# Operands of three small-row matmuls padded with zeros to 128 rows in a graph network kernel

## The chip, the cores and the metric

The kernel runs on one core of a Trainium2 chip. The metric is the device time of one execution in microseconds (us). In the profile PE is TensorE (its matmuls), PEld its weight loads, DVE is VectorE, ACT ScalarE, POOL GpSimd, and SP the engine that issues most transfers; a name with a q (SPq) is an engine's issuing part.

## The reference

Four graph layers run over 6250 nodes of 128 features and 106250 edges sorted by destination, with a layer norm after each: a graph convolution, a gated layer, an attention layer with batch norms, and a relational attention layer with edge types, edge times and a hyperbolic distance. The change touches two places. The first prepares the last layer's decay, a small network on an edge's weight and type:

```python
dec_in = jnp.concatenate([edge_time[:, None], et], axis=-1)
decay_raw = jnp.tanh(jax.nn.relu(dec_in @ Wd1 + bd1) @ Wd2 + bd2)
```

The second is the per-edge part of the last layer, its queries with a type row and its keys with a time row (32 features):

```python
q_dst = Q[dst] + rel_q[edge_type].reshape(-1, H, DH)
k_src = K[src] + rel_k[edge_type].reshape(-1, H, DH)
k_src = k_src + (time_emb @ Wt + bt).reshape(-1, H, DH)
euclid = jnp.sum(q_dst * k_src, axis=-1) / np.float32(np.sqrt(DH))
man_dist = jnp.linalg.norm(m[src] - m[dst], axis=-1)[:, None]
```

## The kernel before

Edges are padded to 208 units of 512 (`UNIT`), four blocks of 128 (`K4`). Every edge stage is a loop of visits, about one for each unit; a hardware loop runs over turns of 8 visits (`TV`), and most buffers have four slots (`R`, `slot(b)`). In a visit b of unit u POOL issues four indirect transfers that gather source rows (`gather_unit`, line 1126), SP issues the plain loads, PE multiplies, DVE and ACT work on the results. Each engine runs its own program in the order written; they meet only at semaphores. `nth(i, b)` counts how often a slot has been used, `past(i, b, k)` names the slot of k visits ago.

The edge stages in order of time are `edges_gcn` (l0), `edges_gated_out`, `edges_gated_in`, `edges_attention`, `edges_relational` (l3) and `edges_weighted`. Two of them are changed.

**`edges_gcn`.** A visit has on PE one decay matmul of 12 rows (line 1335: `wd1` by `tb`, 512 columns, bf16), four sums of 128x128 fp32 over the gathered messages (line 1340, `msg` by `hot`), and four matmuls 128 x 8 (line 1345). An fp32 matmul stands in the trace as two records.

**`edges_relational`.** A visit has on PE, in this order: `key_sums`, four fp32 matmuls of 35 rows (line 2091: 32 time features, the bias row and two type rows, `te` by `wk`, into `kadd`), and `hand_out`, which for each of four blocks k runs three bf16 matmuls of 128 rows and 256 columns (line 2082: `pt` by `slab`, spreading the destination's query and hyperbolic rows) and one of 6 rows and 128 columns (line 2083: `tb` by `wq`, the type's query row). PE may begin `hand_out` of b once DVE has finished visit b - 2 (`used`), since `q` has two buffers. DVE's `meet` runs lines 2028 (needs `q` and the gathered rows), 2031, 747 (the next `pt`), 2035, 2037, 2039, 2041 and 2044; ACT squares (line 2064) and stores the value rows (line 2065). POOL gathers visit b + 4 into `ks` when DVE has used the slot and ACT's store from it has landed.

Each of the two loops has a block ahead of it in which POOL clears tiles and SP and DVE prepare the small weights; a block ends when every engine has reached its end, so the loop starts with the last of them.

Of the kernel before, what the change touches and what calls it, by code (L numbers as in the profile page):

```python
# [6 lines left out]
P = 128  # L7
D = 128
# [5 lines left out]
UNIT = P * K4  # L14
# [6 lines left out]
R = 4  # L21
# [5 lines left out]
TE = 35  # L27
TB = 15
WB = 12
# [17 lines left out]
BF16 = mybir.dt.bfloat16  # L47
# [41 lines left out]
def rolling(eng, last):  # L89


    yield 0, False
    with eng.Fori(1, last) as i:
        yield i, False
    yield last, True
# [109 lines left out]
def split(eng, steps, x, hi, mid, lo):  # L205

    steps.done(eng.tensor_copy(hi, x))
    steps.settle()
    steps.done(eng.tensor_tensor(x, x, hi, ALU.subtract))
    steps.settle()  # L210
    steps.done(eng.tensor_copy(mid, x))
    steps.settle()
    steps.done(eng.tensor_tensor(x, x, mid, ALU.subtract))
    steps.settle()
    steps.done(eng.tensor_copy(lo, x))
# [965 lines left out]
def edges_gcn(net, hs, acc, dec_rows):  # L1181
# [3 lines left out]
    n = net.scope("l0_")  # L1185
    with n:
        idx = n.sb("idx", [P, TV, K4], I32)
        msg = n.sb("msg", [P, R, K4, D])
        hot = n.sb("hot", [P, R, K4, P])
        tb = n.sb("tb", [WB, R, UNIT], BF16)  # L1190
        w3 = n.sb("w3", [3, P])
        cut3 = n.sb("cut3", [3, 3, P], BF16)
        wd1 = n.sb("wd1", [WB, P], BF16)
        wd2 = n.sb("wd2", [P, H])
        hid = n.sb("hid", [P, UNIT])
        dec = n.sb("dec", [P, NU * K4, H])
# [4 lines left out]
        hot_in, summed, sums_free, tb_in, hid_in = (n.sems(s, R) for s in ("hot_in", "summed", "sums_free", "tb_in", "hid_in"))  # L1201
        idx_in = n.sems("idx_in", TV)
        zeroed, loaded, cut, placed, relu, pd_in, dec_in, dec_out, blanked, order = (n.sem(x) for x in (
            "zeroed", "loaded", "cut", "placed", "relu", "pd_in", "dec_in", "dec_out", "blanked", "order"))
        got = n.gather_sems("got", R)
        with nc.Block() as block:
            @block.gpsimd
            def _(eng):
                for w in (w3, wd2, wd1):
                    eng.memset(w[:, :], 0.0).then_inc(zeroed, 1)  # L1210
                eng.memset(blank[:, :, :], 0.0)

            @block.sync
            def _(eng):
                eng.wait_ge(zeroed, 3)
                eng.dma_start(w3[0:1, 0:HID], dram["L3_gnn_Wd1"][0:1, :]).then_inc(loaded, 16)
                eng.dma_start(w3[2:3, 0:HID], dram["L3_gnn_Wd1"][1:2, :]).then_inc(loaded, 16)
                eng.dma_start(w3[1:2, 0:HID], dram["L3_gnn_bd1"].rearrange("(o d) -> o d", o=1)).then_inc(loaded, 16)
                eng.dma_start(w3[1:2, HID:HID + 1], dram["one"].rearrange("(o d) -> o d", o=1)).then_inc(loaded, 16)
                eng.dma_start(wd2[0:HID, :], dram["L3_gnn_Wd2"]).then_inc(loaded, 16)  # L1220
                eng.dma_start(wd2[HID:HID + 1, :], dram["L3_gnn_bd2"].rearrange("(o d) -> o d", o=1)).then_inc(loaded, 16)
                eng.wait_ge(cut, 1 + SPLIT_STEPS)

                rows = [(0, 0), (0, 1), (0, 2), (0, 0), (0, 1), (0, 0)]
                rows += [(1, c) for c in range(3)] + [(2, c) for c in range(3)]
                for to, (of, c) in enumerate(rows):
                    eng.dma_start(wd1[to:to + 1, :], cut3[of:of + 1, c, :]).then_inc(placed, 16)
                eng.wait_ge(placed, 16 * WB)

            @block.vector  # L1230
            def _(eng):
                eng.wait_ge(loaded, 16 * 6)
                steps = Steps(eng, cut)
                steps.done(eng.tensor_scalar(w3[:, :], w3[:, :], net.type_scale[0:3, 0:1], None, ALU.mult))
                steps.settle()
                split(eng, steps, w3[:, :], cut3[:, 0, :], cut3[:, 1, :], cut3[:, 2, :])

        with nc.Block() as block:
            @block.sync
            def _(eng):  # L1240
                first_sources(net, eng, idx, idx_in)
                for i, final in rolling(eng, last_turn(net, eng)):
                    units = look_up_units(net, eng, i, TV if final else TV + AHEAD)
                    for b in range(TV):
                        s = slot(b)
                        load_sources(net, eng, i, b, units, final, idx, idx_in, got)
                        eng.wait_ge(hid_in[s], nth(i, b))
                        mark(eng, net.marks)
                        eng.dma_start(tb[:, s, :], net.parts[0:WB, bass.ds(units[b] * UNIT, UNIT)]).then_inc(tb_in[s], 16)
                eng.wait_ge(dec_in, turn_count(net, eng) * TV)  # L1250
                mark(eng, net.marks)
                eng.dma_start(dec_rows, dec[:, :, :].rearrange("p t h -> p (t h)")).then_inc(dec_out, 16)
                eng.wait_ge(dec_out, 16)
                eng.wait_ge(blanked, 16 * (NB + 1))
# [682 lines left out]
def edges_relational(net, kvm, q3_parts, m_parts, met, v_rows):  # L1937
# [3 lines left out]
    n = net.scope("l3_")  # L1941
    with n:
# [3 lines left out]
        places = n.sb("places", [P, R, UNIT], BF16)  # L1946
        pt = n.sb("pt", [P, R, UNIT], BF16)
        slab = n.sb("slab", [P, R, 3, 2 * D], BF16)
        te = n.sb("te", [TE, R, UNIT])
        tb = n.sb("tb", [6, R, UNIT], BF16)  # L1950
        wk = n.sb("wk", [TE, D])
        rel = n.sb("rel", [2, D])
        cut2 = n.sb("cut2", [2, 3, D], BF16)
        wq = n.sb("wq", [6, D], BF16)
        within = n.sb("within", [P, K4])
        new = n.sb("new", [P, K4, H + 1])
        q = [n.ps(f"q{b}", [P, K4, 2 * D]) for b in range(2)]
# [2 lines left out]
        places_in, slab_in, pt_in, q_in, te_in, v_out, used, squared, keyed = (n.sems(x, R) for x in (  # L1960
            "places_in", "slab_in", "pt_in", "q_in", "te_in", "v_out", "used", "squared", "keyed"))
        idx_in = n.sems("idx_in", TV)
        zeroed, loaded, cut, placed, dve, k_in = (n.sem(x) for x in ("zeroed", "loaded", "cut", "placed", "dve", "k_in"))
        marks = net.marks
        PER = 5
        with nc.Block() as block:
            @block.gpsimd
            def _(eng):
                eng.memset(met[:, :, :], 0.0).then_inc(zeroed, 1)

            @block.sync
            def _(eng):
                eng.dma_start(wk[0:32, :], dram["L3_gnn_Wt"]).then_inc(loaded, 16)
                eng.dma_start(wk[32:33, :], dram["L3_gnn_bt"].rearrange("(o d) -> o d", o=1)).then_inc(loaded, 16)
                for t in range(2):
                    eng.dma_start(wk[34 - t:35 - t, :], dram["L3_gnn_rel_k"][t:t + 1, :]).then_inc(loaded, 16)
                eng.dma_start(rel[:, :], dram["L3_gnn_rel_q"]).then_inc(loaded, 16)
                eng.wait_ge(cut, SPLIT_STEPS)
                for c in range(3):
                    eng.dma_start(wq[c:c + 1, :], cut2[1:2, c, :]).then_inc(placed, 16)  # L1980
                    eng.dma_start(wq[3 + c:4 + c, :], cut2[0:1, c, :]).then_inc(placed, 16)
                eng.wait_ge(placed, 16 * 6)

            @block.vector
            def _(eng):
                eng.wait_ge(loaded, 16 * 5)
                steps = Steps(eng, cut)
                split(eng, steps, rel[:, :], cut2[:, 0, :], cut2[:, 1, :], cut2[:, 2, :])

        with nc.Block() as block:  # L1990
            @block.sync
            def _(eng):
                first_sources(net, eng, idx, idx_in)
                for i, final in rolling(eng, last_turn(net, eng)):
                    units, bases = look_up_units(net, eng, i, TV if final else TV + AHEAD), look_up_bases(net, eng, i)
                    for b in range(TV):
                        load_sources(net, eng, i, b, units, final, idx, idx_in, got)
                        s, unit, at = slot(b), units[b], bases[b]
                        load_places(net, eng, i, b, places, places_in, pt_in)
                        eng.wait_ge(q_in[s], nth(i, b))  # L2000
                        mark(eng, marks)
                        eng.dma_start(slab[:, s, :, 0:D], q3_parts[bass.ds(at, P), :].rearrange("p (c d) -> p c d", d=D)).then_inc(slab_in[s], 16)
                        eng.dma_start(slab[:, s, :, D:2 * D], m_parts[bass.ds(at, P), :].rearrange("p (c d) -> p c d", d=D)).then_inc(slab_in[s], 16)
                        eng.dma_start(te[0:33, s, :], dram["te"][:, bass.ds(unit * UNIT, UNIT)]).then_inc(te_in[s], 16)
                        eng.dma_start(te[33:35, s, :], net.type_rows[:, bass.ds(unit * UNIT, UNIT)]).then_inc(te_in[s], 16)
                        eng.dma_start(tb[:, s, :], net.parts[TB - 6:TB, bass.ds(unit * UNIT, UNIT)]).then_inc(te_in[s], 16)

            @block.gpsimd
            def _(eng):
# [664 lines left out]
```

## Time and profile before

| | |
|---|---|
| median of 3 runs | 7813.6 us (7812.06 to 7823.24) |
| the profiled execution's own time | 7809.48 us |
| its span, first to last instruction | 7807.8 us |
| PE busy | 4721.5 us (60%) |
| DVE busy | 4481.7 us (57%) |
| POOL busy | 4507.1 us (58%) |
| mean granted TensorE clock | 0.657 of full speed |

The engines' totals lie close together because the edge stages have different limits, so the stages have to be read one at a time. The granted clock is given as a share of 2.4 GHz: 0.50 is a stretch spent wholly at 1.2 GHz, 1.00 one wholly at 2.4 GHz, and what lies between is a mixture of the two.

### The profile page before, as it was taken

How to read it: one execution, taken by the hardware profiler on the slowest of the kernel's cores; microseconds unless marked ns; L12 is line 12 of the kernel's file. 1: busy time of each engine (PE TensorE's matmuls, PEld its weight loads, DVE VectorE, ACT ScalarE, POOL GpSimd, SP SyncE). 2: the span in 40 equal slices, each digit the busy share in tenths (PEclk: the TensorE clock that was granted, in tenths of full speed). 3: DMA queues.
4: the chain of work that ended last, by engine and by line, in shares of the span. 5: the costliest groups of instructions: out<-in, count | busy, mean ns of one | idle time of the engine just before them, and what ended most of it. 6: DMA issues, size and time to landing. Idle time of an engine off the chain costs nothing. (4 is left out here: it accounts for less than half of the span.)

```text
span 7807.8 us, 117490 instructions
## 1 busy us (share of the span) xinstructions
PE 4721.5 (60%) x26407; PEld 3515.9 (45%) x26407; DVE 4481.7 (57%) x13238; ACT 665.0 (9%) x1645; POOL 4507.1 (58%) x4785
## 2 busy tenths in 40 slices
PE   1367777622222245555546666673799999509965
PEld 0256666512222244455525555531455555307744
DVE  7733333352233245555557777757566666649967
ACT  0011111100000000000010000012011111101122
POOL 0067777657777767777727777710566666205631
PEclk9955555555555567777768888876555555559977
DMA  1032222235555545555525555512888898504420
GB/s 60 18 113 53 52 52 52 64 110 150 149 149 149 140 139 159 153 161 156 158 89 150 148 150 149 148 43 89 225 247 250 247 249 248 134 6 120 123 52 12
DMA packets 954095, 998.71 MB, mean 128 GB/s; under 512 B 402155, under 2 KB 715699, under 8 KB 953579
## 3 DMA queue, kind: packets, MB, share of 16 engines
q1 hardware_dynamic: 663683, 490.72, 23.8%
q0 software_dynamic: 173296, 438.96, 19.5%
q10 hardware_dynamic: 117024, 68.06, 2.8%
q14 instruction: 67, 0.55, 0.0%
q8 instruction: 25, 0.41, 0.0%
HBM read 816.09 MB, written 181.12 MB: 128 GB/s over the span
## 5 line engine op out<-in xcount | busy, mean ns | idle before, releaser
L1156 DVE TENSOR_SCALAR l_hot<-iota,rel 128x128 f32<-128x128 f32 x3328 | 773.2, 300 | 875.8 <-PE l_sums L1340 675.4
L1126 POOL DMA_INDIRECT l_ks<-kvm,l_idx x832 | 787.6, 947 | 441.0 <-issue 327.4
L1126 POOL DMA_INDIRECT l_msg<-hs,l_idx x832 | 845.6, 1016 | 291.9 <-issue 215.2
L1126 POOL DMA_INDIRECT l_xs<-x,l_idx x832 | 808.9, 972 | 348.7 <-issue 223.8
L1126 POOL DMA_INDIRECT l_kvs<-kv,l_idx x832 | 804.9, 967 | 283.3 <-issue 224.9
L801 POOL DMA_INDIRECT sorted_rows<-l_rows,l_to_i x832 | 806.9, 970 | 267.0 <-issue 223.1
L851 PE MATMUL l_q<-l_slab,l_pt 128*128 128x128 bf16 x2496 | 303.7, 311 | 771.4 <-DVE l_pt L747 765.0
L997 PE MATMUL l_backs<-l_low,l_back 128*128 128x128 f32 x2080 | 400.8, 352 | 561.1 <-DVE l_low L962 558.8
L2082 PE MATMUL l_q<-l_slab,l_pt 128*128 128x256 bf16 x2496 | 682.4, 412 | 0.0
L851 PEld LDWEIGHTS l_q<-l_slab,l_pt 128*128 128x128 bf16 x2496 | 249.0, 144 | 826.2 <-DVE l_pt L747 537.0
L997 PEld LDWEIGHTS l_backs<-l_low,l_back 128*128 128x128 f32 x2080 | 340.8, 249 | 618.0 <-DVE l_low L962 615.9
L1340 PE MATMUL l_sums<-l_hot,l_msg 128*128 128x128 f32 x1664 | 427.4, 439 | 236.4 <-DMA l_msg<-hs,l_idx 236.4
L1340 PEld LDWEIGHTS l_sums<-l_hot,l_msg 128*128 128x128 f32 x1664 | 370.5, 328 | 336.8 <-issue 224.0
L2091 PE MATMUL l_kadd<-l_wk,l_te 35*128 35x128 f32 x1664 | 430.9, 437 | 107.0 <-DMA l_tb<-parts 107.0
L1609 PE MATMUL l_both<-l_hot,l_msg 128*128 128x128 f32 x1664 | 292.0, 329 | 334.4 <-DVE l_msg L1552 333.8
L2091 PEld LDWEIGHTS l_kadd<-l_wk,l_te 35*128 35x128 f32 x1664 | 369.7, 324 | 131.8 <-DMA l_tb<-parts 107.6
L825 DVE SCALAR_TENSOR_TENSOR l_inside<-rel 128x4 f32 (+1 forms) x208 | 33.8, 163 | 687.7 <-DMA sorted_rows<-l_rows,l_to_i 686.2
L1609 PEld LDWEIGHTS l_both<-l_hot,l_msg 128*128 128x128 f32 x1664 | 244.9, 226 | 399.9 <-DVE l_msg L1552 396.7
L1345 PEld LDWEIGHTS l_pd<-l_wd,l_hid 128*128 128x128 f32 x1664 | 379.8, 333 | 31.5 <-ACT l_hid L1322 31.5
L1345 PE MATMUL l_pd<-l_wd,l_hid 128*128 128x8 f32 x1664 | 356.7, 344 | 31.2 <-ACT l_hid L1322 31.2
L2082 PEld LDWEIGHTS l_q<-l_slab,l_pt 128*128 128x128 bf16 x2496 | 233.4, 123 | 171.5 <-issue 46.6
L2028 DVE TENSOR_TENSOR l_ks<-l_ks,l_q 128x512 f32<-128x512 f32 x208 | 142.9, 687 | 270.3 <-PE l_q L2083 270.2
(395 smaller groups left out, 8602.7 us busy)
## 6 DMA issues: line engine op xcount, KB each, us to landing
l_ea<-in_ea SPq DMA_DIRECT2D x416, 256.0 KB
l_places<-rel_rows SPq DMA_DIRECT2D x624, 128.0 KB, 3.5
l_back<-sorted_rows SPq DMA_DIRECT2D x260, 264.0 KB, 3.4
v_rows<-l_ks ACTq DMA_DIRECT2D x208, 256.0 KB, 5.1
l_v<-v_rows SPq DMA_DIRECT2D x208, 256.0 KB
l_slab<-q_parts SPq DMA_DIRECT2D x416, 96.0 KB
l_slab<-x_parts SPq DMA_DIRECT2D x208, 96.0 KB, 3.4
l_slab<-m_parts SPq DMA_DIRECT2D x208, 96.0 KB
```

The costliest lines, as they stand in the source:

```text
L801: eng.indirect_dma_start(out=net.sorted_rows, out_offset=bass.IndirectOffsetOnAxis(ap=to_i[:, s, k:k + 1], axis=0), in_=rows[:, s, k, :], ...
L825: eng.scalar_tensor_tensor(out=inside[:, :], in0=rel, scalar=float(1 - P), in1=rel, op0=ALU.add, op1=ALU.mult).then_inc(dve, 1)
L851: mm = eng.matmul(q[s][:, k, :], pt[:, s, k * P:(k + 1) * P], slab[:, s, c, :], start=(c == 0), stop=(c == 2))
L997: mm = eng.matmul(backs[t][:, :], back[:, t, k, 0:D], low[:, t, k, :], start=(k == 0), stop=(k == K4 - 1))
L1126: return eng.indirect_dma_start(out=out, out_offset=None, in_=table, in_offset=bass.IndirectOffsetOnAxis(ap=idx, axis=0))
L1156: made = eng.tensor_scalar(hot[:, slot(b), k, :], net.iota[:, :], place, None, ALU.is_equal)
L1340: mm = eng.matmul(sums[s][:, :], msg[:, s, k, :], hot[:, s, k, :], start=(k == 0), stop=(k == K4 - 1))
L1345: mm = eng.matmul(pd[:, k, :], hid[:, k * P:(k + 1) * P], wd2[:, :], start=True, stop=True)
L1609: mm = eng.matmul(sums[a], msg[:, a, k, :], hot[:, a, k, :], start=(k == 0), stop=(k == K4 - 1))
L2028: eng.tensor_tensor(mk, mk, q[b % 2][:, :, D:2 * D], ALU.subtract).then_inc(squared[s], 1)
L2082: eng.matmul(q[b % 2][:, k, :], pt[:, s, k * P:(k + 1) * P], slab[:, s, c, :], start=(c == 0), stop=False, skip_group_check=True)
L2091: mm = eng.matmul(kadd[s][:, k, :], te[:, s, k * P:(k + 1) * P], wk[:, :], start=True, stop=True)
```

## The change

Five tiles grow to 128 rows: `tb` and `wd1` in `edges_gcn`, and `te`, `tb`, `wk` and `wq` in `edges_relational` (`wd1` was cleared before, too, in its 12 rows). The rows above the old ones hold zeros. They are cleared by POOL in the block ahead of each loop; the loads in the loops write the same rows as before and leave the zeros in place. In `edges_relational` SP now waits until `wk` and `wq` are cleared before it loads them, and the clearing of `met` (7488 elements in each of 128 partitions), which stood first, comes last. The matmul lines are not edited; they take the tiles' whole height, so each now has 128 rows. Numbers of matmuls, columns, loads and bytes loaded stay the same.

```diff
@@ edges_gcn
-        tb = n.sb("tb", [WB, R, UNIT], BF16)
+        tb = n.sb("tb", [P, R, UNIT], BF16)
-        wd1 = n.sb("wd1", [WB, P], BF16)
+        wd1 = n.sb("wd1", [P, P], BF16)
...
                 for w in (w3, wd2, wd1):
                     eng.memset(w[:, :], 0.0).then_inc(zeroed, 1)
                 eng.memset(blank[:, :, :], 0.0)
+                eng.memset(tb[:, :, :], 0.0)
...
-                        eng.dma_start(tb[:, s, :], net.parts[0:WB, bass.ds(units[b] * UNIT, UNIT)]).then_inc(tb_in[s], 16)
+                        eng.dma_start(tb[0:WB, s, :], net.parts[0:WB, bass.ds(units[b] * UNIT, UNIT)]).then_inc(tb_in[s], 16)
@@ edges_relational
-        te = n.sb("te", [TE, R, UNIT])
-        tb = n.sb("tb", [6, R, UNIT], BF16)
-        wk = n.sb("wk", [TE, D])
+        te = n.sb("te", [P, R, UNIT])
+        tb = n.sb("tb", [P, R, UNIT], BF16)
+        wk = n.sb("wk", [P, D])
-        wq = n.sb("wq", [6, D], BF16)
+        wq = n.sb("wq", [P, D], BF16)
...
             @block.gpsimd
             def _(eng):
-                eng.memset(met[:, :, :], 0.0).then_inc(zeroed, 1)
+                for w in (wk, wq):
+                    eng.memset(w[:, :], 0.0).then_inc(zeroed, 1)
+                for rows in (te, tb):
+                    eng.memset(rows[:, :, :], 0.0)
+                eng.memset(met[:, :, :], 0.0)
 
             @block.sync
             def _(eng):
+                eng.wait_ge(zeroed, 2)
                 eng.dma_start(wk[0:32, :], dram["L3_gnn_Wt"]).then_inc(loaded, 16)
...
-                        eng.dma_start(tb[:, s, :], net.parts[TB - 6:TB, bass.ds(unit * UNIT, UNIT)]).then_inc(te_in[s], 16)
+                        eng.dma_start(tb[0:6, s, :], net.parts[TB - 6:TB, bass.ds(unit * UNIT, UNIT)]).then_inc(te_in[s], 16)
```

Nothing moves inside the loops. The one place where instructions move is the head of `edges_relational`. On POOL, after the previous stage's end, before stood:

```order
L1967 UNCONDITIONAL_BRANCH
L1969 MEMSET e_met 128x7488
L1966 UNCONDITIONAL_BRANCH
L2008 UNCONDITIONAL_BRANCH
L1138 TENSOR_LOAD last_i
L1138 ISA x2
L1126 DMA l_ks<-kvm,l_idx 128x384
```

and now stands:

```order
L1968 UNCONDITIONAL_BRANCH
L1971 MEMSET l_wk 128x128
L1971 MEMSET l_wq 128x128
L1973 MEMSET l_te 128x2048
L1973 MEMSET l_tb 128x2048
L1974 MEMSET e_met 128x7488
L1967 UNCONDITIONAL_BRANCH
L2014 UNCONDITIONAL_BRANCH
L1138 TENSOR_LOAD last_i
L1138 ISA x2
L1126 DMA l_ks<-kvm,l_idx 128x384
```

Four clears come ahead of that of `met`, and all of them ahead of the branch into the loop and its first gather. On SP, in the same block, before stood (the waits in brackets; a semaphore bears the name of its first use in the program):

```order
L1971 UNCONDITIONAL_BRANCH [waits barrier_Pool_Activation_PE_DVE_SP_release]
L1973 DMA l_wk<-in_L_gnn_Wt 32x128
L1974 DMA l_wk<-in_L_gnn_bt 1x128
L1976 DMA l_wk<-in_L_gnn_rel_k 1x128 x2
L1977 DMA l_rel<-in_L_gnn_rel_q 2x128
```

and now stands:

```order
L1976 UNCONDITIONAL_BRANCH [waits barrier_Pool_Activation_PE_DVE_SP_release]
L1979 DMA l_wk<-in_L_gnn_Wt 32x128 [waits n0_rows_out]
L1980 DMA l_wk<-in_L_gnn_bt 1x128
L1982 DMA l_wk<-in_L_gnn_rel_k 1x128 x2
L1983 DMA l_rel<-in_L_gnn_rel_q 2x128
```

The order is the same; the first load, and with it the four behind it, now waits for the clearing of `wk` and `wq` (the semaphore shown as `n0_rows_out` is this stage's `zeroed`).

## Rows read from the trace of the kernel before

**Rows 1.** The page: busy by engine; PE clock and transfers in 40 slices.

```profile
PE 4721.5 (60%) x26407; PEld 3515.9 (45%) x26407; DVE 4481.7 (57%) x13238; ACT 665.0 (9%) x1645; POOL 4507.1 (58%) x4785
...
PEclk9955555555555567777768888876555555559977
DMA  1032222235555545555525555512888898504420
```

**Rows 2.** Windows: stretch, its length, busy us (xcount) per engine, clock, DMA share, GB/s.

```profile
400.00:1520.00 1120.00, 847.29 (x3518) 742.04 (x3519) 409.10 (x1187) 164.16 (x413) 845.44 (x832) 0.50 0.24 63
1740.00:2700.00 960.00, 275.40 (x2265) 225.94 (x2266) 290.35 (x1132) 0.00 (x0) 730.36 (x754) 0.50 0.54 149
...
4100.00:5110.00 1010.00, 684.87 (x5548) 549.31 (x5546) 759.54 (x2386) 45.60 (x199) 768.06 (x795) 0.85 0.56 149
5550.00:6700.00 1150.00, 1150.00 (x4700) 645.01 (x4698) 785.75 (x1763) 123.46 (x196) 741.25 (x784) 0.50 0.90 248
7060.00:7480.00 420.00, 411.81 (x3172) 328.87 (x3169) 406.52 (x1370) 83.90 (x398) 253.81 (x398) 1.00 0.44 122
```

**Rows 3.** The tile kadd: durations min/median/max, first and last start.

```profile
L2091 PE MATMUL l_kadd<-l_wk,l_te x1664: 417/417/579, 5505.8 to 6723.2; 35*128 35x128 f32 x185
```

**Rows 4.** Timeline of PE, one relational visit: start, length, what, xcount.

```profile
6001.14 0.82 PE L2082 MATMUL l_q<-l_slab,l_pt 128*128 128x256 bf16 x3
...
6002.11 0.82 PE L2082 MATMUL l_q<-l_slab,l_pt 128*128 128x256 bf16 x3
...
6005.00 2.07 PE L2091 MATMUL l_kadd<-l_wk,l_te 35*128 35x128 f32 x8
6007.01 0.61 PE L2082 MATMUL l_q<-l_slab,l_pt 128*128 128x256 bf16 x2
```

**Rows 5.** Timeline of PE's weight loads in that visit, one of four such rows.

```profile
6002.85 0.10 PEld L2083 LDWEIGHTS l_q<-l_wq,l_tb 6*128 6x128 bf16 x1 [0.41 <-issue]
```

**Rows 6.** Timeline of PE, 128-row work in the gated and attention stages.

```profile
2822.52 2.07 PE L997 MATMUL l_backs<-l_low,l_back 128*128 128x128 f32 x8 [7.02 <-DVE l_low L962]
2824.38 1.91 PE L1004 MATMUL l_sums<-l_hot,l_xs 128*128 128x128 f32 x8
...
4404.18 2.04 PE L1609 MATMUL l_both<-l_hot,l_msg 128*128 128x128 f32 x8 [2.92 <-DVE l_msg L1552]
4406.01 1.49 PE L1597 MATMUL l_q<-l_slab,l_pt 128*128 128x128 bf16 x12
4407.43 1.14 PE L1606 MATMUL l_both<-l_hot,l_s 128*8 128x128 f32 x8
```

**Rows 7.** Timeline of PE's weight loads at that change of operands.

```profile
4405.80 1.43 PEld L1597 LDWEIGHTS l_q<-l_slab,l_pt 128*128 128x128 bf16 x12
```

**Rows 8.** Groups by line and shape: busy us, mean ns of one, idle before.

```profile
L851 PE MATMUL l_q<-l_slab,l_pt 128*128 128x128 bf16 x2496 | 303.7, 311 | 771.4 <-DVE l_pt L747 765.0 <-issue 6.3
L2083 PE MATMUL l_q<-l_wq,l_tb 6*128 6x128 bf16 x832 | 235.4, 283 | 0.0
...
L851 PEld LDWEIGHTS l_q<-l_slab,l_pt 128*128 128x128 bf16 x2496 | 249.0, 144 | 826.2 <-DVE l_pt L747 537.0 <-issue 289.2
L2083 PEld LDWEIGHTS l_q<-l_wq,l_tb 6*128 6x128 bf16 x832 | 82.0, 99 | 340.8 <-issue 340.8
```

**Rows 9.** Windows, as rows 2, of 20 us near the relational loop's start.

```profile
5510.00:5530.00 20.00, 20.00 (x83) 11.14 (x82) 13.11 (x31) 1.89 (x3) 12.25 (x14) 0.50 0.96 268
```

**Rows 10.** Waits in the relational loop (5550 to 6700): total us, times, longest.

```profile
DVE l_ks L2028 <- PE l_q L2083: 257.6, 195, 1.6
POOL l_ks L1126 <- DMA v_rows<-l_ks: 80.7, 106, 2.7
```

**Rows 11.** Timeline of POOL and DVE at the head of the relational stage.

```profile
5480.38 6.34 POOL L1969 MEMSET e_met<- 128x7488 f32 x1 [97.44 <-POOLq L164]
5482.98 3.81 DVE L207 CAST l_cut<-l_rel 2x128 bf16<-2x128 f32 x1 [9.19 <-DMA l_rel<-in_L_gnn_rel_q]
...
5487.14 0.21 DVE L211 CAST l_cut<-l_rel 2x128 bf16<-2x128 f32 x1
```

**Rows 12.** Waits in the graph convolution's loop (400 to 1530).

```profile
PE l_sums L1340 <- DMA l_msg<-hs,l_idx: 236.4, 200, 2.0
```

## The prediction

> **What bounds the kernel now.** I read the page first. Its totals name no bound: PE, DVE and POOL are each busy for less than two thirds of the span [rows 1]. Its slices do say something: PE's clock reads 5 in the stretch where the transfers read 8 and 9. So I next cut the span into stages [rows 2]. In the relational loop, 5550 to 6700, PE is busy for 1150.00 of 1150.00 us, while DVE has 785.75, POOL 741.25, and the transfers 0.90. It is the only stage of the five in which one engine has no gap, and it has none at a granted clock of 0.50, the lower level of 1.2 GHz. The 784 gathers there are 196 visits, so a visit takes 1150 / 196 = 5.87 us. The tile kadd confirms the pace: its matmuls start from 5505.8 to 6723.2, and 1217.4 us over 207 steps are 5.88 us [rows 3].
>
> The timeline shows what these 5.88 us are [rows 4]. One block of `hand_out` (three matmuls of 128 rows and the one of 6) takes from 6001.14 to 6002.11, that is 0.97 us; `key_sums` (8 records of 35 rows) takes from 6005.00 to 6007.01, 2.01 us. 4 x 0.97 + 2.01 = 5.89. DVE waits for PE's last matmul of a visit for 257.6 us in 195 visits, 1.32 us each [rows 10]; without that wait its visit would take 5.87 - 1.32 = 4.55 us. POOL is not the bound: its gathers' pace elsewhere is 960 us for 754 and 1010 us for 795, so 5.09 and 5.08 us for four [rows 2].
>
> In the graph convolution (400 to 1520) PE is busy for 847.29 of 1120 us, also at 0.50, but its waits are for gathered messages, 236.4 us in 200 visits [rows 12]. POOL makes its 832 gathers there in 1120 us, 5.4 us a visit with the start included. That loop goes at the pace of its gathers.
>
> **The change part by part.** *Relational loop, PE.* Nothing is added or removed; the same 24 records a visit get 128 rows. Two things can move.
>
> First the weight loads. Before the 6-row matmul its load finds the load path idle for 0.41 us [rows 5]: it does not start while the matmul ahead of it still runs, and the next 128-row load does not either. Where all operands have 128 rows, the loads of line 1597 start at 4405.80, while the eighth matmul of line 1609 runs until 4404.18 + 2.04 = 4406.22, although type and columns change too [rows 6, 7]. So I take the gaps to be those of the change of rows. Cost of a padded visit at 1.2 GHz, from all-128-row rows: eight fp32 records take 4406.01 - 4404.18 = 1.83 or 2824.38 - 2822.52 = 1.86 us; twelve bf16 matmuls of 128 columns take 4407.43 - 4406.01 = 1.42, so 0.118 us each; a 256-column one counts as two of these, so a block is 7 x 0.118 = 0.83 us [rows 6]. Sum: 1.86 + 4 x 0.83 = 5.18 us, against 5.89.
>
> Here a rule of the Trainium skill speaks against the change. "TensorE: Matmul & The Clock Gate", Part 3, says that a weight load overlaps a running matmul only when the two use different row groups; padded operands use all of them, and by it nothing would be gained, the slower rival below. The row at 4405.80 shows an overlap with both at 128 rows. "TensorEngine Tiling (Array Packing)", Key Properties, says that changing the tiling mode drains TensorE, and the 0.41 us agree with that.
>
> Second the clock. The attention stage, with PE busy for 684.87 of 1010 us, has 0.85, and the weighted stage with 411.81 of 420 has 1.00, while the relational loop without a gap has 0.50 [rows 2]. What the first two have in common is 128 rows throughout. So I expect the padded loop to be granted more than 0.50, about the attention stage's 0.8, because its stream of matmuls is alike. At 1.00 the padded visit would take half of 5.18, 2.6 us; at a mixture between the two. The graph convolution argues for caution: 0.50 with only 207 of its 3518 records at 12 rows. The Trainium skill's page "TensorE: Matmul & The Clock Gate", Part 1, says that the clock follows how busy PE has been. By that a loop busy for 1150 us would already be at 2.4 GHz and padding could not raise it; the trace disagrees with its 0.50.
>
> Either step alone takes PE off the path, so what sets the end is what comes next. Candidates, a visit: DVE 4.55 us, POOL 5.08, the padded PE at most 5.18, and the transfers: 0.90 x 5.87 = 5.28 us of all sixteen engines' time, which do not change. The transfers come last. They will not be packed without a gap: the fullest 20 us show 0.96 and 268 GB/s [rows 9], and by the 248 GB/s of the loop [rows 2] a visit at that rate takes 5.87 x 248 / 268 = 5.43 us. The bounds are 5.28 (share of 1.00) and 5.28 / 0.96 = 5.50; I take 5.40. Gain: (5.88 - 5.40) x 207 = 99 us. The stall that goes from DVE returns as a wait for gathered rows (line 2028) or for the slabs, and POOL's wait for the stores, 80.7 us in 106 [rows 10], grows.
>
> *Head of the relational loop.* The clear of `met` takes 6.34 us for 7488 elements, 0.85 ns each; DVE's first cast, of 2 x 128 elements, takes 3.81 us where the third takes 0.21, and ends at 5486.79, with that clear at 5486.72 [rows 11]. The cast waits for POOL's clear. Now `te` and `tb` (2048 each, 1.74 us at that rate) and two weights of 128 (0.1 each at that rate) come ahead of it: 3.7 us later for the cast and all behind it: the split, SP's loads of `wq`, the first gather. Bounds: 0.4 (only SP's wait, if the cast slips in ahead of the long clear) and 4.5. I take 4 us.
>
> *Graph convolution.* One clear of 2048, 1.7 us, behind the three that SP waits for, under loads and a split that follow anyway: nothing, at most 1.7 us if DVE's first step has to wait. In the loop PE gets shorter by one load gap a visit, at most 0.41 us, or more if the clock rose; the gathers' landing covers it, since PE already waits 236.4 / 200 = 1.2 us for them [rows 12]. Without that cover it would gain up to 0.41 x 208 = 85 us; I take 0.
>
> Sum: 7809.48 - 99 + 4 = 7714 us for the profiled execution, with a span of 7713. The median of the runs lies 4 above the profiled execution's time, so 7718 us.
>
> **Rivals.** *The gathers' pace sets it.* If transfers pack better than I think, POOL is next with 5.08: (5.88 - 5.08) x 207 = 166, less 4: 7652 us. For: POOL's four gathers are the shortest cycle that other stages reach, and rates over 248 GB/s do occur [rows 9]. Against: 5.28 us of transfers do not fit into 5.08. Chance 0.15.
>
> *Transfers crowd.* Slots are held longer when gathers, stores and slabs land late together, and a visit takes 5.6 to 5.75: at 5.65, 48 - 4 = 44 us gained, 7770 us. For: POOL already waits for stores, up to 2.7 us at a time [rows 10]. Against: four slots are four visits deep, 21 us, and a fuller 20 us than that did occur [rows 9]. Chance 0.12.
>
> *The change does not do what it says.* Gaps and clock stay, PE remains the bound with 5.88, and the head costs 4: 7818 us, 0.05% over. For: the graph convolution has 0.50 with hardly a matmul of few rows [rows 2], so the rows need not be what holds the clock, and the gap ahead of a load could belong to the change of tile. Against: no such gap stands at the change of tile at 4405.80 [rows 7]. Chance 0.07.
>
> *Slower.* The padded loads hide behind nothing and cost more. A 128-row bf16 matmul at 0.50 has 311 ns against 283 for 6 rows, its load 144 against 99 [rows 8]: 0.073 us four times a visit, 0.29 x 207 = 60 us, and 4: 7878 us. It decides from the point where a padded visit on PE exceeds 5.88 us. Against: the overlap at 4405.80. Chance 0.04. The rule on row groups of the Trainium skill's "TensorE: Matmul & The Clock Gate", Part 3, gives this outcome; the trace does not agree with it, by the same row.
>
> *The forecast* itself, 5.28 to 5.55 us a visit, 7693 to 7749, has 0.62.
>
> **How the numbers follow.** The predicted time is the likeliest's, 7718. The range goes from the gathers' pace, 7652, to transfers that crowd, 7775 (5.67 us a visit), which leaves out about 0.13 above and 0.02 below. A measurement of this kernel tells 0.2%, 16 us, from no change. Faster by more than that: 0.62 + 0.15 + 0.12, less a little for crowding to 5.8, 0.88. Within: 0.07. Slower: 0.05.
>
> **What would show it.** Right: PE's busy share in the loop falls well under 1 with line 2028 waiting for transfers, the load of the `wq` matmul has no 0.41 us ahead of it, the clock of the loop reads above 0.50, the transfers' share reads 0.95 or more, and a visit takes 5.3 to 5.5 us; the graph convolution keeps its length. Wrong: PE still without a gap (then the loads did not overlap), or a share that stays at 0.90 with a visit of 5.8 (then some chain of waits, not the transfers, comes next), or a graph convolution that gets shorter.

## The result and the profile after

The changed kernel takes 7650.78 us in the median of 4 runs (7639.0 to 7653.36), against 7818.42 us (7812.06 to 7824.59) for the kernel before in the same series: a ratio of 0.978, 95% interval 0.9768 to 0.9792. The forecast was 7718 us with a range from 7652 to 7775, so the time lies 1 us below the range. The gain was forecast with 95 us and is 168.

The page of the changed kernel, with its totals by engine, the clock's and the transfers' slices, and the gathers of the attention and of the relational stage:

```profile
PE 4148.9 (54%) x26407; PEld 3388.2 (44%) x26407; DVE 4480.4 (59%) x13238; ACT 665.2 (9%) x1645; POOL 4511.5 (59%) x4790
...
PEclk9955555555555557777868888886688888659977
DMA  2032222235555545555525555550499999504410
...
L1126 POOL DMA_INDIRECT l_kvs<-kv,l_idx x832 | 806.3, 969 | 283.3 <-issue 222.4
...
L1126 POOL DMA_INDIRECT l_ks<-kvm,l_idx x832 | 788.0, 947 | 268.3 <-issue 207.4
```

Beside [rows 1], PE has lost 572.6 us of its busy time, and the clock's long row of fives near the end has become eights. DVE, POOL and ACT are as busy as before.

The windows of the stages answer to [rows 2]; the relational loop is cut at 6500, since it ends earlier now:

```profile
400.00:1520.00 1120.00, 826.46 (x3520) 728.19 (x3520) 409.16 (x1187) 164.52 (x415) 845.04 (x832) 0.50 0.24 63
...
4100.00:5110.00 1010.00, 695.19 (x5544) 559.69 (x5544) 758.74 (x2381) 45.61 (x199) 768.34 (x794) 0.84 0.57 149
5550.00:6500.00 950.00, 603.86 (x4574) 514.51 (x4575) 762.11 (x1717) 119.76 (x190) 718.44 (x760) 0.88 1.02 291
```

Only the relational loop goes at another pace: PE's share fell from 1.00 to 0.64 and its clock rose from 0.50 to 0.88. The loop makes 190 visits in 950 us, 5.00 us each. The transfers' share is 1.02, at 291 GB/s. The gathers, 760 in 950 us, start 1.25 us apart on average. The tile kadd, beside [rows 3], gives the pace more exactly:

```profile
L2097 PE MATMUL l_kadd<-l_wk,l_te x1664: 274/275/582, 5512.9 to 6545.5; 128*128 128x128 f32 x185
```

(6545.5 - 5512.9) / 207 = 4.99 us a visit; the loop is 184.8 us shorter than before. A visit on PE, beside [rows 4], here at 2.4 GHz, and the weight loads in it, beside [rows 5]:

```profile
6000.01 0.49 PE L2088 MATMUL l_q<-l_slab,l_pt 128*128 128x256 bf16 x3 [0.40 <-DVE e_met L2050]
6000.33 0.22 PE L2089 MATMUL l_q<-l_wq,l_tb 128*128 128x128 bf16 x1
6000.39 0.49 PE L2088 MATMUL l_q<-l_slab,l_pt 128*128 128x256 bf16 x3
...
6001.54 1.11 PE L2097 MATMUL l_kadd<-l_wk,l_te 128*128 128x128 f32 x8
```

```profile
6000.33 0.26 PEld L2088 LDWEIGHTS l_q<-l_slab,l_pt 128*128 128x128 bf16 x3
6000.61 0.10 PEld L2089 LDWEIGHTS l_q<-l_wq,l_tb 128*128 128x128 bf16 x1
```

A block takes 6000.39 - 6000.01 = 0.38 us where it took 0.97; it is at 2.4 GHz now, and was at 1.2. The load for the `wq` matmul has no idle time noted ahead of it, where 0.41 us stood in [rows 5], and PE waits for DVE to release `q`. The waits of the loop, beside [rows 10]:

```profile
PE l_q L2088 <- DVE e_met L2050: 347.6, 163, 4.8
POOL l_ks L1126 <- issue: 186.5, 611, 0.6
...
POOL l_ks L1126 <- DMA v_rows<-l_ks: 29.2, 96, 0.3
DVE l_ks L2034 <- DMA l_ks<-kvm,l_idx: 29.0, 44, 1.5
```

DVE no longer waits for PE. POOL's longest wait for a store is 0.3 us, which is also the gap that stands between any two gathers. So POOL now issues one gather after another.

The head of the relational stage, beside [rows 11], on POOL and then on DVE:

```profile
5484.19 0.20 POOL L1971 MEMSET l_wk<- 128x128 f32 x1 [97.45 <-POOLq L164]
...
5484.47 1.81 POOL L1973 MEMSET l_te<- 128x2048 f32 x1
5486.22 1.81 POOL L1973 MEMSET l_tb<- 128x2048 bf16 x1
5487.97 6.41 POOL L1974 MEMSET e_met<- 128x7488 f32 x1
5503.94 0.98 POOL L1126 DMA_INDIRECT l_ks<-kvm,l_idx  x1 [9.56 <-DMA l_idx<-in_src_tiles]
```

```profile
5487.15 0.95 DVE L207 CAST l_cut<-l_rel 2x128 bf16<-2x128 f32 x1 [9.54 <-DMA l_rel<-in_L_gnn_rel_q]
5488.13 0.28 DVE L209 TENSOR_TENSOR l_rel<-l_rel,l_cut 2x128 f32<-2x128 f32 x1
5488.45 6.00 DVE L211 CAST l_cut<-l_rel 2x128 bf16<-2x128 f32 x1
```

The first gather comes 5503.94 - 5484.19 = 19.75 us after POOL's first clear in this profile. Before, where that clear was `met`'s [rows 11], it was

```profile
5496.97 0.98 POOL L1126 DMA_INDIRECT l_ks<-kvm,l_idx  x1 [10.25 <-DMA l_idx<-in_src_tiles]
```

and so 5496.97 - 5480.38 = 16.59 us. The head costs 3.2 us.

### The profile page after: what moved, and what is told of

Read it like the earlier page. It is cut to its first block and busy times, and to the rows that moved or that the text cites. A ratio compares the mean times of both kernels' runs of the same rounds, so it can differ in the third digit from the quotient of the medians.

```text
span 7637.3 us, 117495 instructions
## 1 busy us (share of the span) xinstructions
PE 4148.9 (54%) x26407; PEld 3388.2 (44%) x26407; DVE 4480.4 (59%) x13238; ACT 665.2 (9%) x1645; POOL 4511.5 (59%) x4790
## 5 line engine op out<-in xcount | busy, mean ns | idle before, releaser
L2088 PE MATMUL l_q<-l_slab,l_pt 128*128 128x256 bf16 x2496 | 421.5, 312 | 374.6 <-DVE e_met L2050 373.1
L2097 PE MATMUL l_kadd<-l_wk,l_te 128*128 128x128 f32 x1664 | 264.4, 308 | 111.7 <-DMA l_tb<-parts 111.7
L747 DVE TENSOR_SCALAR l_pt<-l_places,rank 128x512 bf16<-128x512 bf16 x624 | 230.6, 370 | 129.1 <-DMA l_places<-rel_rows 114.4
L2097 PEld LDWEIGHTS l_kadd<-l_wk,l_te 128*128 128x128 f32 x1664 | 236.6, 219 | 118.4 <-DMA l_tb<-parts 112.8
```

What stands on the lines that cost most here:

```text
L747: eng.tensor_scalar(pt[:, s, :], places[:, s, :], net.rank[:, 0:1], None, ALU.is_equal).then_inc(pt_in[s], 1)
L2088: eng.matmul(q[b % 2][:, k, :], pt[:, s, k * P:(k + 1) * P], slab[:, s, c, :], start=(c == 0), stop=False, skip_group_check=True)
L2097: mm = eng.matmul(kadd[s][:, k, :], te[:, s, k * P:(k + 1) * P], wk[:, :], start=True, stop=True)
```

## The experiments

All are compared with the kernel before on the same chip, but for the three runs on what sets the pace, which are read beside the changed kernel. The pace is always that of the tile kadd, first to last start over 207 steps.

**Only the time matmul padded.** `te` and `wk` have 128 rows, `tb` and `wq` stay at 6, the graph convolution is unpadded.

```diff
-        tb = n.sb("tb", [P, R, UNIT], BF16)
+        tb = n.sb("tb", [6, R, UNIT], BF16)
-        wq = n.sb("wq", [P, D], BF16)
+        wq = n.sb("wq", [6, D], BF16)
```

> Only te and wk of the relational loop are padded to 128 rows; its tb and wq stay at 6 rows, the graph convolution is as before. Theory 'loads' (matmuls of few rows next to matmuls of 128 keep each other's weight loads from overlapping, and that alone made PE the bound): the four blocks of hand_out keep 0.97 us each and key_sums shrinks from 2.01 to about 1.86, so a visit takes 5.73 us at the granted clock of 0.50 and the kernel gains about 30 us against the one before, 7788. Theory 'clock' (few-row matmuls hold the clock at 0.50, and its rise is what frees PE): 20 of the 24 records of a visit now have 128 rows, the clock rises above 0.50 and a visit goes to 5.0 us, 7650. In between if both count: the clock rises in part of the loop.

Measured: 7646.62 us, ratio 0.9776 (0.9759 to 0.9792), the whole gain within the noise. Its window of the loop, and two stretches of its weight loads, one at 2.4 GHz and one at 1.2 GHz:

```profile
5550.00:6500.00 950.00, 770.95 (x4578) 470.19 (x4578) 764.06 (x1716) 119.66 (x190) 718.74 (x760) 0.85 1.02 291
```

```profile
6001.06 0.09 PEld L2088 LDWEIGHTS l_q<-l_wq,l_tb 6*128 6x128 bf16 x1 [0.21 <-issue]
...
6002.62 0.10 PEld L2088 LDWEIGHTS l_q<-l_wq,l_tb 6*128 6x128 bf16 x1 [0.41 <-issue]
```

The gaps ahead of the 6-row loads are all there, 0.41 us at the lower clock and 0.21 at the higher. The clock rose to 0.85. At 1.2 GHz this visit would need 4 x 0.97 + 1.86 = 5.74 us on PE, and it takes (6543.0 - 5509.5) / 207 = 4.99. So the rise of the clock is enough without the gaps' removal, and theory "loads", which gave 7788 us, falls as the only cause. The edit changed nothing in the loop but the height of `te` and `wk`, so it is this height that raised the clock.

**Only the type matmul padded.** `tb` and `wq` have 128 rows, `te` and `wk` 35.

```diff
-        te = n.sb("te", [P, R, UNIT])
+        te = n.sb("te", [TE, R, UNIT])
-        wk = n.sb("wk", [P, D])
+        wk = n.sb("wk", [TE, D])
```

> Only tb and wq of the relational loop are padded to 128 rows; te and wk stay at 35 rows. Theory 'loads': the four gaps of 0.41 us ahead of the wq loads go, a block takes 0.75 to 0.83 us, key_sums keeps 2.01: a visit takes 5.0 to 5.3 us even at 0.50, 7650 to 7700. Theory 'clock': a third of the records still has 35 rows, the clock stays at 0.50 and PE without a gap: 7800.

Measured: 7643.02 us, ratio 0.9768 (0.9751 to 0.9784), the whole gain again. In the loop:

```profile
5550.00:6500.00 950.00, 739.37 (x4573) 576.69 (x4573) 760.08 (x1713) 119.86 (x190) 718.74 (x758) 0.74 1.01 291
```

The clock rose here too, to 0.74, and the gaps ahead of the `wq` loads are gone. The run fits the time of theory "loads" but not its clock of 0.50, so it does not separate the two. Theory "clock" with its 7800 us is refuted in that form: the expectation that one third of the records at 35 rows would hold the clock down was wrong.

**65 rows and 64 rows.** All four tiles of the relational loop get the same height.

```diff
-        te = n.sb("te", [P, R, UNIT])
-        tb = n.sb("tb", [P, R, UNIT], BF16)
-        wk = n.sb("wk", [P, D])
-        wq = n.sb("wq", [P, D], BF16)
+        te = n.sb("te", [65, R, UNIT])
+        tb = n.sb("tb", [65, R, UNIT], BF16)
+        wk = n.sb("wk", [65, D])
+        wq = n.sb("wq", [65, D], BF16)
```

> te, tb, wk and wq of the relational loop have 65 rows, not 128. Theory 'loads': if a load fails to overlap because two neighbours use different parts of the array's height, 65 rows should behave like 128 in that respect: no gap ahead of the wq loads, a visit on PE of 4.7 to 5.2 us even at 0.50, the loop at 5.0 to 5.2 us, 7650 to 7690. Theory 'clock' by the number of rows: with half the rows the granted clock lies well below the padded kernel's 0.88, perhaps at 0.50 to 0.6; if the clock is what matters the time lies between 7650 and 7818.

> te, tb, wk and wq have 64 rows, one fewer than in the run with 65. Theory 'loads': the gap of 0.41 us ahead of the wq loads is still there, because 64 rows are a smaller tile of the array than 128, PE stays without a gap with 5.88 us a visit, and the time is that of before, 7818 plus 3 for the clears. Theory 'clock' by the number of rows alone: one row makes no difference, so this run equals the one with 65 rows.

Measured with 65 rows: 7655.13 us, ratio 0.9787 (0.9771 to 0.9803). With 64 rows: 7770.35 us, ratio 0.993 (0.9913 to 0.9946). One row makes 115 us. The windows of the loop with 65 rows and with 64:

```profile
5550.00:6500.00 950.00, 725.33 (x4560) 600.12 (x4560) 761.48 (x1712) 119.70 (x190) 718.55 (x760) 0.72 1.01 291
```

```profile
5550.00:6500.00 950.00, 940.32 (x4088) 537.37 (x4087) 678.78 (x1531) 107.15 (x170) 645.62 (x681) 0.53 0.94 261
```

The weight loads ahead of the `wq` matmul, with 65 rows and then with 64:

```profile
6002.41 0.15 PEld L2088 LDWEIGHTS l_q<-l_wq,l_tb 65*128 65x128 bf16 x1
```

```profile
6003.09 0.10 PEld L2088 LDWEIGHTS l_q<-l_wq,l_tb 64*128 64x128 bf16 x1 [0.41 <-issue]
```

With 65 rows the load overlaps the running matmul as it does with 128: it starts at 6002.41, while the `slab` matmuls ahead of it run until 6001.98 + 0.84 = 6002.82.

```profile
6001.98 0.84 PE L2087 MATMUL l_q<-l_slab,l_pt 128*128 128x256 bf16 x3
```

With 64 the 0.41 us are there. So the gap does not grow with the number of missing rows; it is there or not, and the step lies between 64 and 65. That an operand of 65 rows counts as a tile as tall as its neighbours' 128 is the reading that fits; the traces show only the step. With 64 rows all around, the `wq` and `te` matmuls still agree with each other. The last `wq` matmul of a visit and the `key_sums` behind it, with 64 rows and then in the kernel before:

```profile
6004.07 0.29 PE L2088 MATMUL l_q<-l_wq,l_tb 64*128 64x128 bf16 x1
6004.15 2.02 PE L2096 MATMUL l_kadd<-l_wk,l_te 64*128 64x128 f32 x8
```

```profile
6004.79 0.28 PE L2083 MATMUL l_q<-l_wq,l_tb 6*128 6x128 bf16 x1
```

`key_sums` begins 6004.15 - 6004.07 = 0.08 us after that matmul, where it took 6005.00 - 6004.79 = 0.21 [rows 4]. That is part of why this run is not as slow as expected: (6679.6 - 5518.4) / 207 = 5.61 us a visit instead of 5.88. The rest is the clock, 0.53: in this stretch at 0.50 a visit takes 6009.86 - 6004.15 = 5.71 us.

These two runs bear on two rules of the Trainium skill. "TensorEngine Tiling (Array Packing)", Key Properties, says that a change of tiling mode drains TensorE, and its list of modes has one of 64 rows; the step between 64 and 65 rows agrees. "TensorE: Matmul & The Clock Gate", Part 3, says that a load overlaps only with another row group; the measurements disagree, since the loads of 65 and 128 rows overlap with matmuls of 128.

**Gaps without the clock.** `tb` and `wq` with 65 rows, `te` and `wk` with 35.

> tb and wq of the relational loop have 65 rows, te and wk stay at 35, the graph convolution is as before. This keeps the number of rows low and takes away the four load gaps ahead of the wq loads. Theory 'either step alone is enough': the granted clock stays near 0.50, PE needs 4 x 0.75 + 2.01 = 5.0 us a visit at 1.2 GHz and is busy without much of a gap, and a visit takes 5.0 to 5.1 us: about 7650. Theory 'the clock did it, the gaps did not': with the clock near 0.50 a visit stays at 5.5 us or more, above 7740.

Measured: 7642.25 us, ratio 0.9779 (0.9764 to 0.9794), 5.01 us a visit. The mean clock of the loop is 0.63, higher than expected, but long stretches lie wholly at 1.2 GHz. One of them, and the first and the last whole `key_sums` in it:

```profile
6050.00:6150.00 100.00, 100.00 (x472) 76.43 (x471) 80.27 (x181) 12.51 (x21) 75.63 (x81) 0.50 1.01 292
```

```profile
6052.07 2.07 PE L2096 MATMUL l_kadd<-l_wk,l_te 35*128 35x128 f32 x8
...
6143.99 2.07 PE L2096 MATMUL l_kadd<-l_wk,l_te 35*128 35x128 f32 x8
```

In these 100 us PE has no gap at a clock of 0.50, and a visit takes it (6143.99 - 6052.07) / 18 = 5.11 us. POOL's 81 gathers start 1.25 us apart, 5.00 a visit, so PE falls behind by 0.11 us a visit there, and makes it good in the stretches at a higher clock. The overlap of the loads alone thus brings PE from 5.88 to 5.11 us, 0.77 of the 0.89 that the changed kernel gains; with `key_sums` at the same height, too, it is 4.94 (below, from the run with 65 rows), just under POOL's pace. The rise of the clock alone takes PE off the path; the overlap alone makes it level with POOL.

**What sets the pace now.** Three runs change the padded kernel's relational loop. The first leaves out half of the value rows when it stores them (the weighted stage reads the stored half twice, so the output is another), the second stores them twice, the third gives POOL one more operation a visit.

```diff
-                        eng.dma_start(v_rows[bass.ds(units[b] * UNIT, UNIT), :].rearrange("(p k) d -> p k d", k=K4),
-                                      ks[:, s, :, D:2 * D]).then_inc(v_out[s], 16)
+                        eng.dma_start(v_rows[bass.ds(units[b] * UNIT, UNIT), :].rearrange("(p k) d -> p k d", k=K4)[:, 0:2, :],
+                                      ks[:, s, 0:2, D:2 * D]).then_inc(v_out[s], 16)
...
```

> The padded kernel, but the relational loop stores only half of each visit's value rows (128 KB less to write a visit; the later loop reads the stored half twice, so the output is not the reference's). Theory 'POOL': the padded loop goes at the pace of four gathers issued one after another, so its visit stays at 4.99 us and the transfers' share falls from 1.02 to about 0.93. Theory 'transfers': the loop is held by the transfer engines, and a visit takes 4.99 x 0.93 / 1.02 = 4.55 us.

```diff
...
+                        eng.dma_start(v_again[bass.ds(units[b] * UNIT, UNIT), :].rearrange("(p k) d -> p k d", k=K4),
+                                      ks[:, s, :, D:2 * D]).then_inc(v_out[s], 16)
```

> The padded kernel, but the relational loop stores each visit's value rows a second time into another table. Theory 'transfers are at their limit with a share of 1.02': the work of a visit grows from 5.09 to 5.96 us of all engines, so a visit takes 5.85 us and the time grows by about 178 us over the padded kernel. Theory 'POOL' with room left in the transfer engines: a visit takes less than that, down to 4.99 us, and the share goes above 1.02; where it stops is the real limit.

```diff
...
+                        eng.wait_ge(idled, i * TV + b)
+                        mark(eng, marks)
+                        eng.memset(spare[:, :], 0.0).then_inc(idled, 1)
```

> The padded kernel, with one clear of a spare 128x512 tile (about 0.47 us) on POOL behind the four gathers of a visit in the relational loop. Theory 'POOL': a visit grows by all of it, from 4.99 to 5.4 to 5.6 us, 85 to 125 us in all. Theory 'transfers': POOL has room, a visit stays at 4.99 us.

Measured, one execution each: 7628.72, 7683.15 and 7713.53 us. The tile kadd in the three:

```profile
L2097 PE MATMUL l_kadd<-l_wk,l_te x1664: 274/275/580, 5508.8 to 6539.6; 128*128 128x128 f32 x185
```

```profile
L2100 PE MATMUL l_kadd<-l_wk,l_te x1664: 274/275/582, 5520.9 to 6595.9; 128*128 128x128 f32 x185
```

```profile
L2101 PE MATMUL l_kadd<-l_wk,l_te x1664: 274/275/581, 5506.4 to 6623.3; 128*128 128x128 f32 x185
```

The paces are 4.98, 5.19 and 5.40 us. With half the store the visit stays at 4.98 although the share falls to 0.95 over the same 950 us, so the transfers did not hold the loop:

```profile
5550.00:6500.00 950.00, 600.00 (x4578) 511.47 (x4579) 762.30 (x1715) 120.39 (x191) 718.58 (x759) 0.88 0.95 265
```

One clear of 0.55 us more on POOL makes the visit 0.41 us longer, three quarters of it, with the gap to the next gather shrinking from 0.30 to 0.16:

```profile
6010.33 0.95 POOL L1126 DMA_INDIRECT l_ks<-kvm,l_idx  x1 [0.16 <-POOL l_spare L2024]
6011.59 0.95 POOL L1126 DMA_INDIRECT l_ks<-kvm,l_idx  x1 [0.30 <-issue]
```

Theory "POOL" holds. Its "all of it" was too much, and so were its 85 us for the whole kernel: the loop is (5.40 - 4.99) x 207 = 85 us longer, but the one execution only 63 to 75 us longer than the changed kernel's two medians. The window of the doubled store shows how far the transfer engines go:

```profile
5550.00:6500.00 950.00, 598.92 (x4388) 508.32 (x4387) 734.33 (x1649) 115.34 (x183) 692.16 (x732) 0.85 1.08 331
```

They moved 331 GB/s at a share of 1.08. Of the two runs on the transfers only this one has a longer visit, by 0.20 us where the first theory wanted 0.86.

**Only the decay matmul padded.** The relational loop as before.

> Only tb and wd1 of the graph convolution are padded; the relational loop is as before. If that loop goes at the pace of its gathers, its length stays within 1 us of 1120 and the time is that of before within 0.2%. If the load gap ahead of its 12-row matmul or its clock mattered, it would gain up to 85 us, 7735.

Measured: 7816.93 us, ratio 1.0 (0.9991 to 1.0009). In the graph convolution:

```profile
400.00:1520.00 1120.00, 827.58 (x3525) 729.35 (x3526) 408.13 (x1182) 165.13 (x415) 843.31 (x831) 0.50 0.24 62
```

PE is busy for 20 us less than in [rows 2], and the clock stays at 0.50, although now all its matmuls have 128 rows. The decay matmuls start from 405.1 to 1516.8, 1111.7 us against 1113.9 before; the runs that leave this stage unpadded have 1110.6 to 1116.0, so no gain is shown in the loop or in the total.

**The head in another order.** POOL clears the big tiles after DVE's split; the graph convolution is unpadded.

```diff
                 for w in (wk, wq):
                     eng.memset(w[:, :], 0.0).then_inc(zeroed, 1)
+                eng.wait_ge(cut, SPLIT_STEPS)
                 for rows in (te, tb):
                     eng.memset(rows[:, :, :], 0.0)
```

> Padded as the changed kernel in the relational loop, not in the graph convolution, and at the head of the relational loop POOL clears te, tb and met only after DVE's split is done. If POOL's clears hold up DVE's casts, the third step of the split takes 0.2 us instead of 6.00 and SP's loads of wq start 6 us earlier; POOL's clears then end later, at about 14 us behind the block's start instead of 10, so the first gather comes 2 to 4 us earlier than in the padded kernel (which has it 19.8 us behind its first clear). In the total that is 0.03 to 0.05%, too little to tell from the runs.

> The changed kernel itself, on the same chip as the two beside it: 7640 to 7655.

Measured: 7636.12 us (7624.74 to 7646.07), ratio 0.9769 (0.9756 to 0.9782), beside 7638.95 us (7633.69 to 7644.7), ratio 0.9772 (0.9759 to 0.9785), for the changed kernel again. The third step of the split in this order, and the first gather:

```profile
5483.55 0.21 DVE L211 CAST l_cut<-l_rel 2x128 bf16<-2x128 f32 x1
```

```profile
5498.13 0.98 POOL L1126 DMA_INDIRECT l_ks<-kvm,l_idx  x1 [3.92 <-DMA l_idx<-in_src_tiles]
```

The cast takes 0.21 us instead of 6.00. The first gather comes 5498.13 - 5480.08 = 18.05 us after the first clear instead of 19.75, 1.7 us earlier, less than the 2 to 4 expected, because POOL's own clears now end the block. The intervals of the two kernels overlap, so no gain in the total is shown. (The changed kernel had 7650.78 us in its first series and 7638.95 here; its ratios, 0.978 and 0.9772, agree.)

## Why the prediction was wrong

**What bounded the kernel.** Right: PE, in the relational loop alone, at 5.88 us a visit. The run with only the decay padded confirms the other half, that the graph convolution does not wait for its PE work.

**The weight loads.** Right in kind. The gap is due to the change of rows, and the overlap of loads at equal height was read rightly from [rows 6, 7]. The padded visit was costed at 5.18 us at 1.2 GHz. The run with 65 rows shows such a visit in a stretch of 0.50, on PE:

```profile
6002.73 0.84 PE L2087 MATMUL l_q<-l_slab,l_pt 128*128 128x256 bf16 x3
...
6003.48 2.02 PE L2096 MATMUL l_kadd<-l_wk,l_te 65*128 65x128 f32 x8
6005.48 0.80 PE L2087 MATMUL l_q<-l_slab,l_pt 128*128 128x256 bf16 x3
...
6008.42 1.25 PE L2096 MATMUL l_kadd<-l_wk,l_te 65*128 65x128 f32 x8
```

From one `key_sums` to the next it takes 6008.42 - 6003.48 = 4.94 us, so the term was 0.24 us too high. The four blocks take 6008.42 - 6005.48 = 2.94 us, not 3.32 (one of them 6003.48 - 6002.73 = 0.75, not 0.83), and `key_sums` 2.00, not 1.86. The changed kernel's own blocks start 0.74 and 0.75 us apart where it runs at the lower clock (6006.50, 6007.24 and 6007.99). I suspect that the price of 0.118 us for a 128-column matmul held a part of the switch to the operands behind the twelve, but no run shows it. That either step alone takes PE off the path holds for the clock; the loads alone give 5.11 or 4.94 us against POOL's 5.00.

**The clock.** The direction was right, above 0.50, and so was the size, about 0.8 forecast and 0.88 measured (0.85 in the same kernel's second profile). The reason was not enough: "128 rows throughout" holds for the padded graph convolution, too, and its clock stays at 0.50. The size is therefore luck in part. In the relational loop the rows do move the clock, but why by these amounts is open: the runs with one pair padded have 0.85 and 0.74.

**What comes next.** This is the step that failed. The prediction put the transfers last, with "5.28 us of all sixteen engines' time" as a floor, and took 5.40. It read a share of 1.00 as full, and the fullest 20 us before, 0.96 and 268 GB/s [rows 9], as near the limit. The trace after has 1.02 over 950 us at 291 GB/s, and the doubled store 1.08 at 331. A sum of the packets' times over sixteen engines is no measure that ends at one, since the value goes above one, which it can only do if the times of one engine's packets overlap in the records. The work itself also did not keep its size: 0.90 x 5.87 = 5.28 us a visit before, 1.02 x 4.99 = 5.09 after. The loop went on to the bound of the rival "the gathers' pace", which had a chance of 0.15 because "5.28 us of transfers do not fit into 5.08": that argument was the same error. POOL's wait for the stores, which was to grow, fell from 80.7 us to 29.2.

**The size of that rival.** It was priced at 5.08 us a visit from windows of other stages, and gave 7652; the measured time is 7650.78. The true pace is 4.99, four times the 1.25 us from one gather's start to the next. The gathers of the stage it was taken from take 969 ns each on average, those of the relational loop 947, as the page shows, and four times 0.022 is the difference; the medians are 946 ns in both, so a few long ones, of up to 1467 ns, raise the attention stage's mean. The averages in the page before were 967 and 947. The spacing could be read in the trace before, where the relational loop starts:

```profile
5498.26 0.94 POOL L1126 DMA_INDIRECT l_ks<-kvm,l_idx  x1 [0.31 <-issue]
5499.51 0.95 POOL L1126 DMA_INDIRECT l_ks<-kvm,l_idx  x1 [0.30 <-issue]
```

Those 0.09 us are 19 us over 207 visits, and they are why the range, whose low end was this rival's time, ended 1 us too high. The low end should have been worked out from the gathers' own spacing, which gives (5.88 - 4.99) x 207 = 184 less 4: 7634 us. That the measured time comes within 1.2 us of the rival's is luck: this series gained 168 us where loop and head make 182, and in the later series the same kernel has 7638.95 us, 13 below the rival's.

**The head.** 4 us forecast, 3.2 measured. The cast slipped in ahead of the long clear, as the lower bound allowed, but the third step of the split was caught by it for 6.00 us instead. Which one is caught differs between runs: with 65 and 35 rows it was the first cast, for 7.28 us.

**The sum.** The loop gained 184.8 us and the head gave back 3.2. The profiled spans differ by 170.5. The stages ahead of the relational one ended 3.8 us later in this profile (its first clear at 5484.19 instead of 5480.38), and the stretch behind the loop is 7.2 us longer. In the other padded runs that last stretch is between 1083 and 1089 us, against 1084.6 before and 1091.8 in this profile. Most of it is scatter between executions: the same kernel's second profile has its first clear at 5482.13 and 1088.2 us behind the loop, and that series gained 7819.66 - 7638.95 = 180.7 us, close to 184.8 - 3.2 = 181.6.

**Slower.** Nothing of the slower rival happened. The loads of 128 rows hid behind running matmuls as those of 65 did.

## What to carry to other kernels

When a wait is removed, the next bound has to be priced from its own smallest cycle, start to start, not from a window's mean, and a transfer share near one is no floor until something shows that it does not go higher. In this loop the matmuls with few rows between matmuls of 128 rows cost twice, by loads that did not overlap and by a clock that stayed at 1.2 GHz; padding them with zeros to the neighbours' height cost nothing that shows. The clock's part does not carry over by itself: the graph convolution stayed at 0.50 with 128 rows throughout. Pad where PE is the bound, and leave it where another engine sets the pace.

## What the hardware showed that was not expected

- The height at which loads stop overlapping lies between 64 and 65 rows beside matmuls of 128: 7770 us with 64 rows and 7655 with 65.
- The numbers of rows moved the granted clock of this loop. In loops with the same matmuls and columns it was 0.50 (35 and 6 rows), 0.53 (64), 0.63 (35 and 65), 0.72 (65), 0.74 (35 and 128), 0.85 (128 and 6) and 0.88 (128 and 128), the height of `te` named first. A second profile of the last has 0.85, so steps of 0.03 say nothing. The two with the lowest clock were those in which PE was busiest, 1.00 and 0.99 of the time. The Trainium skill's "TensorE: Matmul & The Clock Gate", Part 1, says that the clock follows how busy PE has been; the trace of the kernel before disagrees, with 0.50 in a loop that was busy for 1150.00 of 1150.00 us.
- The transfers' share reached 1.08 over 950 us, at 331 GB/s.
- A cast of 2x128 elements on DVE took 3.81, 6.00, 7.28, 0.95 or 0.21 us, by how long a clear on POOL was still running. The Trainium skill's "Trainium Architecture — The Big Picture", "What this means for kernel authors", says that the two share a port pair under an exclusive lock. The trace agrees for the cast, whose 6.00 us end at 5494.45 with POOL's clear at 5494.38. It is not so for each operation: the TENSOR_TENSOR ahead of it took 0.28 us while the same clear ran.
